# Token statistics of the last projections computed inside the preceding cross attention

### Which function is being tuned?

```python
x = x + jnp.tanh(g_xattn[1]) * _L1_xattn_ref(_layernorm(x, axis=-1), ctx_768, ...)
x = x + jnp.tanh(g_ffn[1]) * _L1_ffn_ref(_layernorm(x, axis=-1), ...)

def _layernorm(x, axis=-1, eps=1e-05):
    m = jnp.mean(x, axis=axis, keepdims=True)
    v = jnp.var(x, axis=axis, keepdims=True)
    return (x - m) / jnp.sqrt(v + eps)

# _L1_ffn_ref begins with
h = _rmsnorm(x, g1)                  # x * g1 * rsqrt(mean(x * x) + EPS)
c = h @ w_down                       # 128 -> 64 latents
q = _rope(split(c @ wq), pos)
k = _rope(split(c @ wk), pos)
v = split(c @ wv)
...
x = x + o @ w_up                     # the layer-normed x is the residual here
```

### Which lines change?

The statistics and scales of quads 0 to 6 move into the cross attention, one step per slot; the last quad's stay in the projection stage. Two new numbers per token, the product of both scales and the matching shift, let one activation of X replace centring and scaling. Z is still written, half by ScalarE and half by VectorE, at the end of each quad's turn. A filler before the first turn goes from 34 to 8 matmuls.

```diff
+        class Stats:
+            def tile(dve, b):
+                i = dve.bn_stats(d_bn[:, b, :], X[:, b, :])
...
+            def gather(dve, q):       # four bn_aggr
+            def variance(dve, q):     # variance + EPS
+            def root(pool, q):        # rstd = pow(variance, -0.5)
+            def mean_square(pool, q): # rstd * rstd * variance + EPS, three steps
+            def second_root(pool, q): # rms = pow(mean square, -0.5)
+            def both(dve, q):         # rstd * rms
+            def shifts(dve, q):       # -mean * rstd and -mean * both
...
 # cross attention, GpSimd
+                Stats.setup(pool)
                 for n in range(FIRST, LAST):
+                    if 0 <= n // 16 - 2 < NQ - 1:
+                        if n % 16 == 2:
+                            Stats.root(pool, n // 16 - 2)
+                        if n % 16 == 3:
+                            Stats.mean_square(pool, n // 16 - 2)
+                        if n % 16 == 4:
+                            Stats.second_root(pool, n // 16 - 2)
...
 # cross attention, VectorE
+                    if n % 16 >= 12 and 0 <= n // 16 - 1 < NQ - 1:
+                        dve.wait_ge(s_add, n // 16)
+                        Stats.tile(dve, 4 * (n // 16 - 1) + n % 16 - 12)
+                    if 0 <= n // 16 - 2 < NQ - 1:
+                        if n % 16 == 0:
+                            Stats.gather(dve, n // 16 - 2)
+                        if n % 16 == 1:
+                            Stats.variance(dve, n // 16 - 2)
+                        if n % 16 == 7:
+                            Stats.both(dve, n // 16 - 2)
+                        if n % 16 == 8:
+                            Stats.shifts(dve, n // 16 - 2)
...
 # projections, GpSimd
-                roots(0)
-                pool.wait_ge(s_rms, 1)
                 pool.wait_ge(s_wh, 1)
                 keep_low(pool, flat[0:LAT], small["d_rot"][0:LAT], ...).then_inc(s_wl, 1)
                 pool.wait_ge(s_wl, 1)
-                for t in range(1, NQ + 4):
-                    if t < NQ:
-                        roots(t)
-                    if t >= 4:
-                        sums(t - 4)
+                Stats.root(pool, NQ - 1)
+                Stats.mean_square(pool, NQ - 1)
+                Stats.second_root(pool, NQ - 1)
+                for q in range(NQ):
+                    sums(q)
...
 # projections, TensorE
-                keep_busy(pe, bank[7], 34)
+                keep_busy(pe, bank[7], 8)
                 turn(0)
...
 # projections, ScalarE
                 def scale(q):
-                    act.wait_ge(s_z, q + 1)
-                    act.wait_ge(s_rms, q + 1)
+                    act.wait_ge(s_shift2, q + 1)
...
-                        i = act.activation(xn[u][:, j, :], Z[:, b, :], ACT.Copy, scale=rms[:, b:b + 1])
+                        i = act.activation(xn[u][:, j, :], X[:, b, :], ACT.Identity, scale=d_both[:, b:b + 1],
+                                           bias=d_shift[:, b:b + 1])
...
+                def centre(q):
+                    for b in range(4 * q, 4 * q + 2):
+                        act.activation(Z[:, b, :], X[:, b, :], ACT.Identity, scale=d_rstd[:, b:b + 1],
+                                       bias=d_centre[:, b:b + 1])
...
                     act.wait_ge(s_v, q + 1)
                     act.activation(V[:, q * 512:q * 512 + 512], bank[3][:], ACT.Copy).then_inc(s_vcopy, 1)
+                    centre(q)
...
 # projections, VectorE: the loop over statistics, centring and rotation becomes
+                def centre(q):
+                    for b in range(4 * q + 2, 4 * q + 4):
+                        dve.tensor_scalar(Z[:, b, :], X[:, b, :], d_mv[:, b, 0:1], d_rstd[:, b:b + 1], ALU.subtract, ALU.mult)
+
+                keep_high(dve, wrot_high[:].rearrange("p k d -> p (k d)"), small["d_rot"][:]).then_inc(s_wh, 1)
+                for b in range(NB - 4, NB):
+                    Stats.tile(dve, b)
+                Stats.gather(dve, NQ - 1)
+                Stats.variance(dve, NQ - 1)
+                low_latents(0)
+                for q in range(NQ):
+                    wait(dve, s_sum, 2 * q - 2)
+                    for k in range(4):
+                        if k == 3 and q + 1 < NQ:
+                            low_latents(q + 1)
+                        rotate(q, k)
+                    if q == 1:
+                        Stats.both(dve, NQ - 1)
+                        Stats.shifts(dve, NQ - 1)
+                    centre(q)
```

More of the change, by code:

```diff
@@ L1375, in build @@
         token = sb("token", [P, 1])
+        d_bn = sb("d_bn", [P, NB, 6])
+        d_mv = sb("d_mv", [P, NB, 2])
+        d_var = sb("d_var", [P, NB])
+        d_rstd = sb("d_rstd", [P, NB])
+        d_square = sb("d_square", [P, NB])
+        d_rms = sb("d_rms", [P, NB])
+        d_both = sb("d_both", [P, NB])
+        d_shift = sb("d_shift", [P, NB])
+        d_centre = sb("d_centre", [P, NB])
+        d_root = sb("d_root", [P, 4])
+        d_eps = sb("d_eps", [P, 4])
         class Chain:
@@ L1776, in build, with setup @@
         FIRST, LAST = -4, SLOTS + 14
+        s_bn = sem("d_tile_stats")
+        s_mv = sem("d_mean_and_variance")
+        s_var = sem("d_variance_ready")
+        s_root = sem("d_root_set")
+        s_rs = sem("d_rstd")
+        s_sq = sem("d_mean_square_steps")
+        s_rms = sem("d_rms")
+        s_both = sem("d_scale_ready")
+        s_shift2 = sem("d_shifts_ready")
+        class Stats:
+            @staticmethod
+            def tile(dve, b):
+                i = dve.bn_stats(d_bn[:, b, :], X[:, b, :])
+                if b % 4 == 3:
+                    i.then_inc(s_bn, 1)
+            @staticmethod
+            def gather(dve, q):
+                dve.wait_ge(s_bn, q + 1)
+                for b in range(4 * q, 4 * q + 4):
+                    i = dve.bn_aggr(d_mv[:, b, :], d_bn[:, b, :])
+                i.then_inc(s_mv, 1)
+            @staticmethod
+            def variance(dve, q):
+                part = slice(4 * q, 4 * q + 4)
+                dve.wait_ge(s_mv, q + 1)
+                dve.tensor_scalar(d_var[:, part], d_mv[:, part, 1], EPS, None, ALU.add).then_inc(s_var, 1)
+            @staticmethod
+            def setup(pool):
+                pool.memset(d_root[:], -0.5)
+                pool.memset(d_eps[:], EPS).then_inc(s_root, 1)
+                pool.wait_ge(s_root, 1)
+            @staticmethod
+            def root(pool, q):
+                part = slice(4 * q, 4 * q + 4)
+                pool.wait_ge(s_var, q + 1)
+                pool.tensor_tensor(d_rstd[:, part], d_var[:, part], d_root[:], ALU.pow).then_inc(s_rs, 1)
+            @staticmethod
+            def mean_square(pool, q):
+                part = slice(4 * q, 4 * q + 4)
+                pool.wait_ge(s_rs, q + 1)
+                pool.tensor_tensor(d_square[:, part], d_rstd[:, part], d_rstd[:, part], ALU.mult).then_inc(s_sq, 1)
+                pool.wait_ge(s_sq, 3 * q + 1)
+                pool.tensor_tensor(d_square[:, part], d_square[:, part], d_mv[:, part, 1], ALU.mult).then_inc(s_sq, 1)
+                pool.wait_ge(s_sq, 3 * q + 2)
+                pool.tensor_tensor(d_square[:, part], d_square[:, part], d_eps[:], ALU.add).then_inc(s_sq, 1)
+            @staticmethod
+            def second_root(pool, q):
+                part = slice(4 * q, 4 * q + 4)
+                pool.wait_ge(s_sq, 3 * q + 3)
+                pool.tensor_tensor(d_rms[:, part], d_square[:, part], d_root[:], ALU.pow).then_inc(s_rms, 1)
+            @staticmethod
+            def both(dve, q):
+                part = slice(4 * q, 4 * q + 4)
+                dve.wait_ge(s_rms, q + 1)
+                dve.tensor_tensor(d_both[:, part], d_rstd[:, part], d_rms[:, part], ALU.mult).then_inc(s_both, 1)
+            @staticmethod
+            def shifts(dve, q):
+                part = slice(4 * q, 4 * q + 4)
+                dve.wait_ge(s_both, q + 1)
+                dve.scalar_tensor_tensor(d_centre[:, part], d_mv[:, part, 0], -1.0, d_rstd[:, part], ALU.mult, ALU.mult)
+                dve.scalar_tensor_tensor(d_shift[:, part], d_mv[:, part, 0], -1.0, d_both[:, part], ALU.mult,
+                                         ALU.mult).then_inc(s_shift2, 1)
@@ L1982, in build @@
         own = ExitStack()
[L1985 to L1992, removed]
         xn = [sb(f"d_xn{i}", [P, 4, D], ctx=own) for i in range(2)]
         xs = [sb(f"d_xs{i}", [P, 512], ctx=own) for i in range(2)]
[L1995 to L2002, removed]
         s_scaled = sem("d_scaled")
@@ L2025, in _ @@
             def _(pool):
-                pool.memset(root[:], -0.5)
-                pool.memset(tiny[:], EPS).then_inc(s_root, 1)
                 flat = wrot_low[:].rearrange("p k d -> p (k d)")
-                pool.wait_ge(s_root, 1)
                 pool.memset(flat[LAT:P], 0.0).then_inc(s_root, 1)
                 pool.wait_ge(s_root, 2)
[L2033 to L2044, removed]
                 def sums(q):
@@ L2159, in rotate @@
```

### What does the profiler show before the change?

How to read it: one execution, slowest core, us unless ns; L and a number is a source line. 1 busy time by engine, 2 the same in 40 slices (tenths; PEclk the granted TensorE clock), 3 DMA queues, 4 the chain that set the end, 5 groups by cost and what they waited for, 6 DMA issues and landing times. The chain is left out here.

```text
span 1968.6 us, 38346 instructions
## 1 busy us (share of the span) xinstructions
PE 1796.7 (91%) x11912; PEld 1344.8 (68%) x11912; DVE 1507.4 (77%) x3063; ACT 1160.4 (59%) x2977; POOL 1152.2 (59%) x1158
## 2 busy tenths in 40 slices
PE   6888875999999999987999999998889998799998
PEld 3455553788888888864777777775545556588886
DVE  5899977887888778776676766665789997677876
ACT  5466645555555555552677777775456666455554
POOL 4677555776777677652333333334878875667764
PEclk9999987999999999998899999999999997799999
DMA  5111001756555656520000000000000000222212
GB/s 145 34 45 47 28 17 35 168 145 145 129 146 145 144 130 145 129 66 4 5 5 5 5 5 5 1 1 1 1 1 1 0 1 17 75 83 65 81 64 70
DMA packets 99708, 115.17 MB, mean 59 GB/s; under 512 B 18256, under 2 KB 55184, under 8 KB 99568
## 3 DMA queue, kind: packets, MB, share of 16 engines
q1 hardware_dynamic: 98192, 113.16, 22.5%
q10 hardware_dynamic: 1376, 0.30, 0.1%
HBM read 101.76 MB, written 3.28 MB: 53 GB/s over the span
## 5 line engine op out<-in xcount | busy, mean ns | idle before, releaser
L76 POOL TENSOR_TENSOR b_moe_hid_low<-b_moe_hid,b_moe_hid_high 128x512 fp32r<-128x512 f32 x256 | 331.9, 1297 | 172.0 <-ACT b_moe_hid_high L1046 170.0
L1052 ACT ACTIVATE bank<-bank 128x512 f32<-128x512 f32 x384 | 223.5, 582 | 338.7 <-PE bank L83 338.6
L1795 POOL TENSOR_TENSOR XC<-XC,c_recip 128x480 f32<-128x480 f32 x128 | 126.9, 992 | 301.4 <-DVE c_recip L1955 301.4
L1077 DVE TENSOR_TENSOR b_moe_gu<-bank,XC 128x512 f32<-128x512 f32 x256 | 176.7, 690 | 115.1 <-PE bank L83 99.4
L76 POOL TENSOR_TENSOR e_moe_hid_low<-e_moe_hid,e_moe_hid_high 128x512 fp32r<-128x512 f32 x128 | 165.8, 1295 | 83.8 <-ACT e_moe_hid_high L1046 83.0
L1911 ACT ACTIVATE XC<-bank,c_shift 128x120 f32<-128x120 f32 x512 | 177.3, 366 | 21.4 <-DVE c_shift L1945 21.4
L71 DVE CAST c_ts_high<-bank 128x480 fp32r<-128x480 f32 x128 | 84.2, 658 | 137.0 <-PE bank L83 136.3
L1082 DVE TENSOR_TENSOR b_moe_hid<-bank,b_moe_gu 128x512 f32<-128x512 f32 x256 | 177.0, 692 | 8.7
L1046 ACT ACTIVATE b_moe_hid_high<-b_moe_hid 128x512 fp32r<-128x512 f32 x256 | 159.8, 624 | 12.4 <-DVE b_moe_hid L1082 11.7
L1906 ACT ACTIVATE b_YT<-bank 120x512 f32<-120x512 f32 x128 | 76.6, 599 | 106.7 <-PE bank L1843 102.1
L1077 DVE TENSOR_TENSOR e_moe_gu<-bank,XC 128x512 f32<-128x512 f32 x128 | 88.4, 691 | 61.8 <-PE bank L83 50.9
(11 more groups left out here) (394 smaller groups left out, 5634.9 us busy)
## 6 DMA issues: line engine op xcount, KB each, us to landing
XC<-b_comb SPq DMA_DIRECT2D x256, 256.0 KB, 4.4
XC<-e_comb SPq DMA_DIRECT2D x64, 256.0 KB, 3.1
X<-in_x SPq DMA_DIRECT2D x8, 256.0 KB, 6.8
a_att_qs_high<-XC SPq DMA_DIRECT2D x32, 64.0 KB, 1.8
a_att_qs_low<-a_Q_low SPq DMA_DIRECT2D x32, 64.0 KB, 1.8
a_att_ks_high<-a_K_high SPq DMA_DIRECT2D x32, 64.0 KB, 1.8
a_att_ks_low<-a_K_low SPq DMA_DIRECT2D x32, 64.0 KB, 1.9
b_moe_w_gate<-in_b_wgT SPq DMA_DIRECT2D x8, 256.0 KB, 3.0
```

The lines of the kernel that those rows point to most:

```text
L76: return eng.tensor_tensor(low.bitcast(F32R), x, high, ALU.subtract)
L1052: act.activation(gate_b[j % 4][:], gate_b[j % 4][:], ACT.Silu).then_inc(s_silu, 1)
L1077: dve.tensor_tensor(gu[j % 2][:], up_b[j % 2][:], comb[j // 2][:, (j % 2) // share, :], ALU.mult).then_inc(s_gu, 1)
L1795: pool.tensor_tensor(prob[r % 8], prob[r % 8], recip[:, r % 8, :].unsqueeze(2).broadcast_to([P, HG, NKV]), ALU.mult).then_inc(s_norm, 1)
```

### How long did it take before?

| | |
|---|---|
| time, median of 3 runs | 1969.17 us (1969.08 to 1969.76) |
| the profiled execution | 1970.38 us, span 1968.6 us |
| busy: TensorE, VectorE, ScalarE, GpSimd | 91%, 77%, 59%, 59% |
| stretch 860 to 1340 us, in the cross attention: busy TensorE, VectorE, ScalarE, GpSimd | 451.8, 327.6, 326.8, 162.4 us |
| projection stage, first part, 1364.4 to 1382 us: the same | 14.8, 14.7, 4.5, 14.0 us |
| projection stage, rest, 1382 to 1420 us: the same | 31.6, 34.0, 19.3, 29.4 us |

### Did it help?

About level: a run takes 0.47% less time than it did.

The changed kernel took 1963.17 us (median of 12 runs, 1956.37 to 1966.18), the kernel before 1969.69 us beside it (median of 12 runs, 1967.6 to 1978.04); the ratio on record is 0.9953, interval 0.9942 to 0.9963, so about 7 to 11 us faster. (It is not the quotient of the two medians, which would be 0.9967, or 6.5 us: the kernel before scatters upwards by several us.)

A forecast was written before the change was run, and what follows sets the result against it. TensorE was taken to pace the cross attention, waits for statistics the projection start, and a loop through ScalarE the quads. The sum -8.5 - 0.4 + 0.5 = -8.4 us gave 1960.8 us, range 1957.5 to 1964.5.

The forecast's parts named there:

- The main cause, at the stage's start: Projection stage: without the early waits, the first rope product moves from 1380.90 to near 1372.4, gaining about 8.5 us.
- The waits that the prediction named: Projection start: first scaling waits 8.62 us for statistics and centring, the second another 1.75 us for the root mean square.
- The scalings themselves: Projection start: both scalings, 1.28 us each, can run from about 1364.4 and end at 1366.95.
- The attention carried the statistics for nothing: Second cross attention: statistics, about 0.2 us per tile, fit VectorE's 0.70 us idle before a typical key cast; charged 0 to 1 us.
- The short filler: Projection start, before the first turned block: the shortened filler fits beneath the two scalings of 1.28 us each.
- The loop through ScalarE: Quads: two centrings behind the value copy add 0.64 us, making about 4.85 us; seven intervals gain only 0.4 us.
- the danger that it delays the latents in every quad: Quads: centring on both engines stretches intervals to 6.1 us, giving back 8.5 us; about 1970 us; no separate chance given.

### Why was the prediction right?

**The main cause, at the stage's start, was right.** The prediction said that the first scalings would no longer wait for statistics, centring and root mean square, and that the projections would start 8.5 us earlier. The first rope product came 6.9 us after the start of the stage where it had come 16.6 us after it: 9.7 us. With the statistics moved alone, and both norms in their two old steps, the stage took 46.9 us, as in the changed kernel (46.8), against 55.7 before; with the single activation alone it took 57.3. (Both had the short filler.) So the cause of the gain is that the statistics of the first seven quads were ready when the stage began, made in time in which VectorE and GpSimd had been idle. The waits that the prediction named gave 8.0 us of the 8.5: the first copy of a turned block came 3.1 us after the stage's start, where 2.6 had been forecast, against 11.1 before. The scalings themselves had been priced too low, two times 1.28 us where both took 3.19.

**1.7 us more at the start were outside the forecast, and luck for it.** They lie behind that copy, a part that the prediction took as unchanged: the first down product and the filler behind it ran in 1.1 and 1.9 us where they had taken 1.8 and 3.0. Before, TensorE had idled 2.1 us in front of that down product, and the granted clock was 0.57 from 1376 to 1380 us, mostly 1.2 GHz; after, it idled 0.6 us there, and the clock was 1.00, all at 2.4 GHz. No run changed the clock alone, but in the four other kernels that were traced the same two took 1.12 and 1.89 us at a clock of 1.00. Only one execution of the kernel before was traced, so whether its clock falls there each time is open; without that fall the stage would, by this estimate, have gained 7.2 us and not 8.9.

**The attention carried the statistics for nothing, as said.** The prediction charged 0 to 1 us. The stretch from its first addition into X to the last was 344.91 us before and 344.88 after, with 13 us more work on VectorE. VectorE had idled 0.65 to 1.95 us in front of 90 of the 96 key casts of that stretch, and the longest piece put into a slot, the sum of variance and epsilon, took 0.6 us.

**The short filler was a condition, not a gain.** It was put down as fitting beneath the scalings. With 34 matmuls again, in one traced run, the stage lost 4.9 of its 8.9 us. In the kernel before the filler had cost nothing: it ended at 1371.87, before the first quad was scaled (1372.51).

**The loop through ScalarE was right, its step slightly undersized.** The prediction put 0.64 us of centring between ScalarE's copy of a quad's values and its copy of the next turned block, and expected 4.85 us for a quad, so almost no gain over 4.91. The steady quads took 4.97 us, because the two centrings hold the loop 0.77 us. That the average is 4.85, as forecast, is luck: the first interval, which has no centring in front of its copy, took 4.16. The price had been read from an activation with one per-token operand (a scale, 0.394 us each, 1.28 for four that overlap); the new one has two (scale and bias) and takes 0.483. The Trainium skill's page "ScalarE: Activation LUTs", in the section What ACT_TABLE_LOAD costs, says that each such pointer operand adds about 93 ns and that activations back to back overlap by as much; the rows here agree, with 89 ns for the operand and 97 ns for the overlap (eight of 0.483 us in 3.19). With the centring moved in front of the value copy the quads fell to 4.71 us and no further: there VectorE's rotations, centring and latents run without a gap.

**What the sum lacked was the tail.** The prediction looked for VectorE's centring only as the danger that it delays the latents in every quad and stretches an interval to 6.1 us (which over seven intervals of 4.91 would have given back 8.3 us, not 8.5). That did not happen; but in the last quad, where nothing is left to overlap with, the centring of the quad before stands in front of the four last rotations, and the stage's end moved from 4.7 to 5.9 us after the last quad's first rope product. The runs bear this reading out: the four kernels with a centring between the last two quads' rotations have 5.9 us there, the two without, the kernel before and the one with the statistics moved alone, 4.7.

So misses cancelled. Forecast were 8.5 at the start and 0.4 in the quads, less 0.5 for the attention, 8.4 us; measured in the stage were 8.0, 1.7 that go with the clock and 0.4, less 1.2 in the tail, 8.9 us. In the two traces about 2 us of it were missing again behind the stage, in code that did not change; the cause of that is open. Of the whole kernel the forecast was 8.4 us, and the measured ratio gives 7 to 11.

### What carries over to other kernels?

When a stage begins with a short chain of small operations that every engine waits for, look for its inputs in the stage before: here that stage was a pipeline paced by TensorE, and what was made in VectorE's idle slots cost nothing, each piece (0.6 us at most) being shorter than the 0.65 us or more that VectorE had idled in most slots. Price the whole loop before moving work from one engine to another: here the centring taken from VectorE went straight into ScalarE's loop, a quad went from 4.91 to 4.85 us, and taking it out of that loop again uncovered the next limit after 0.26 us (4.97 to 4.71 in the steady quads). And check the fillers: one that was hidden behind a wait becomes the wait when the work comes earlier.

### What did the runs show of the hardware?

VectorE's centring shares something with GpSimd. Timeline of VectorE and GpSimd in the changed kernel, two quads:

```profile
1380.60 1.27 POOL L2127 TENSOR_TENSOR d_KT<-d_part 128x512 f32<-128x512 f32 x1 [1.03 <-DVE d_part L2236]
1380.63 1.26 DVE L1861 SCALAR_TENSOR_TENSOR d_centre<-d_mv,d_rstd 128x4 f32<-128x4 f32 x1
...
1381.82 0.15 DVE L1862 SCALAR_TENSOR_TENSOR d_shift<-d_mv,d_both 128x4 f32<-128x4 f32 x1
1381.89 0.59 DVE L2242 TENSOR_SCALAR XC<-X,d_mv,d_rstd 128x128 f32<-128x128 f32 x2
...
1385.64 1.55 DVE L2242 TENSOR_SCALAR XC<-X,d_mv,d_rstd 128x128 f32<-128x128 f32 x2
1385.80 1.30 POOL L2127 TENSOR_TENSOR d_KT<-d_part 128x512 f32<-128x512 f32 x1 [0.78 <-DVE d_part L2236]
```

Two centrings take 0.59 us while GpSimd is idle and 1.55 us when a rope sum starts between them, and an operation on four columns takes 1.26 us instead of 0.15, until the sum is through. The rotations, which read one operand from PSUM, take 0.67 to 0.69 us throughout, beside a sum or not. The Trainium skill's page "SBUF — State Buffer", in the section Who interferes with whom, describes this as a port pair that VectorE and GpSimd hold exclusively; these rows agree. Halving VectorE's centring thus saved less than half of it: four tiles took 2.1 to 2.3 us in the kernel before when a long GpSimd operation (a sum, or the rounding of the rope weights) ran beside them, 1.1 us when none did, and two beside a sum take 1.55 now.
